# Attention beside the output projection: the order of softmax, scaling, scores and root within a step

## What was changed

VectorE's softmax is cut in three functions. Maximum and shift of the next batch move into the norm of the present tile: the maximum behind the aggregation of the statistics, the shift behind the reciprocal, both ahead of the scaling. TensorE computes the scores of the next batch behind the projection and ahead of the V product. ScalarE takes the root ahead of the copy of o in one step, that of batch 25, where the copy of o (of batch 24) is the first that needs the store of the chunk before; for that ScalarE has the first two pairs of steps written out and not only the first. In all other steps the root stays behind the copy.

```diff
@@ -350,12 +350,12 @@
     proj_done = sem("first_proj_done")
     root_ready = sem("first_root_ready")
 
-    def tail(eng, step):
+    def tail(eng, step, peel=1):
 
         def pair(i, last=False):
             step(i * 2, 0, False)
             step(i * 2 + 1, 1, last)
-        loop(eng, 0, EARLY // 2 - 1, pair)
+        loop(eng, 0, EARLY // 2 - 1, pair, peel=peel)
         pair(EARLY // 2 - 1, last=True)
 
     def sync(sp):
@@ -692,6 +692,11 @@
 
         act.wait_ge(eps_set, 1)
 
+        def take_first_root(t):
+
+            act.wait_ge(norm_step, t * NORM_STEPS + 5)
+            nc.scalar.activation(root[:], moments[:, 1:2], ACT.Sqrt, bias=eps[:]).then_inc(root_ready, 1)
+
         def step(t, u, last):
             b = t + TAIL
             exponentials(b)
@@ -705,13 +710,16 @@
                 take_x1t(t - 1, 1 - u)
             if last:
                 start["split_hi"](act, 0)
-            copy_o(b - 1)
+
+            stores_late = isinstance(t, int) and (b - 1) == (CHUNKS - 1) * BATCHES
+            if not stores_late:
+                copy_o(b - 1)
             if last:
                 copy_o(b)
-
-            act.wait_ge(norm_step, t * NORM_STEPS + 5)
-            nc.scalar.activation(root[:], moments[:, 1:2], ACT.Sqrt, bias=eps[:]).then_inc(root_ready, 1)
-        tail(act, step)
+            take_first_root(t)
+            if stores_late:
+                copy_o(b - 1)
+        tail(act, step, peel=2)
         take_x1t(EARLY - 1, 1)
         start["split_hi"](act, 1)
 
@@ -743,16 +751,21 @@
             dve.wait_ge(o_copied, b)
             nc.vector.transpose(o_turn[:], pv_ps[:]).then_inc(o_turned, 1)
 
-        def softmax(b, beside_v=None):
-
-            step = b * SOFTMAX_STEPS
+        def largest(b):
+
             dve.wait_ge(scores_done, b + 1)
             nc.vector.tensor_reduce(s_max[:], scores_ps[:], AX.X, ALU.max).then_inc(softmax_step, 1)
-            dve.wait_ge(softmax_step, step + 1)
+
+        def shift_scores(b):
+
+            dve.wait_ge(softmax_step, b * SOFTMAX_STEPS + 1)
             nc.vector.tensor_tensor(s_shift[:], scores_ps[:],
                                     s_max[:].unsqueeze(2).to_broadcast([P, QUADS, HEADS]),
                                     ALU.subtract).then_inc(softmax_step, 1)
 
+        def probabilities(b, beside_v=None):
+
+            step = b * SOFTMAX_STEPS
             dve.wait_ge(exp_done, b + 1)
             nc.vector.scalar_tensor_tensor(s_keep[:], scores_ps[:], threshold, s_exp[:],
                                            ALU.is_gt, ALU.mult).then_inc(softmax_step, 1)
@@ -774,7 +787,9 @@
 
         def iteration(chunk, it, split, att, before, x_changes):
             if att:
-                softmax(it - LAG)
+                largest(it - LAG)
+                shift_scores(it - LAG)
+                probabilities(it - LAG)
             for s in range(SLOTS):
                 if x_changes and s == SLOTS - 1:
                     split_x(chunk + 1)
@@ -813,7 +828,7 @@
             for n in range(4, KT):
                 split_wo(n)
 
-        def norm(t, u):
+        def norm(t, u, next_batch):
 
             at_step = t * NORM_STEPS
             dve.wait_ge(proj_done, t + 1)
@@ -828,8 +843,12 @@
                 nc.vector.bn_stats(stats[:, n, :], y_tok[u][:, n * 512:(n + 1) * 512]).then_inc(norm_step, 1)
             dve.wait_ge(norm_step, at_step + 3)
             nc.vector.bn_aggr(moments[:], stats[:]).then_inc(norm_step, 2)
+            if next_batch is not None:
+                largest(next_batch)
             dve.wait_ge(root_ready, t + 1)
             nc.vector.reciprocal(rstd[:], root[:]).then_inc(norm_step, 1)
+            if next_batch is not None:
+                shift_scores(next_batch)
             dve.wait_ge(norm_step, at_step + 6)
             nc.vector.tensor_scalar(y_tok[u][:], y_tok[u][:], moments[:, 0:1], rstd[:],
                                     ALU.subtract, ALU.mult).then_inc(norm_step, 1)
@@ -840,15 +859,17 @@
 
         def step(t, u, last):
             if last:
-                softmax(t + TAIL, lambda: start["split_lo"](dve, 0))
+                probabilities(t + TAIL, lambda: start["split_lo"](dve, 0))
             else:
-                softmax(t + TAIL, split_last_wo if isinstance(t, int) and t == 0 else None)
+                probabilities(t + TAIL, split_last_wo if isinstance(t, int) and t == 0 else None)
             turn_o(t + TAIL - 1)
             if last:
                 turn_o(t + TAIL)
             else:
                 split_o(t + 1, 1 - u)
-            norm(t, u)
+            norm(t, u, None if last else t + (TAIL + 1))
+        largest(TAIL)
+        shift_scores(TAIL)
         tail(dve, step)
 
     def tensor(pe):
@@ -931,7 +952,6 @@
         def step(t, u, last):
             b = t + TAIL
             first = isinstance(t, int) and t == 0
-            scores(b, b * SOFTMAX_STEPS)
             pe.wait_ge(o_ready, t + 1)
             if not isinstance(t, int) or t > 1:
 
@@ -946,7 +966,10 @@
                 project(t, u, range(0, 3))
                 turn_x1(t - 1, 1 - u)
                 project(t, u, range(3, KT), closes=True).then_inc(proj_done, 1)
+            if not last:
+                scores(b + 1, (b + 1) * SOFTMAX_STEPS)
             probs_by_v(b)
+        scores(TAIL, TAIL * SOFTMAX_STEPS)
         tail(pe, step)
         start["project"](pe, lambda: turn_x1(EARLY - 1, 1))
```

## What the kernel has to compute

```python
q, k, v = ((x @ W.T + b).reshape(B, S, 32, 32) for each of q, k, v)    # x: 2 x 1024 tokens, hidden 1024
scores = einsum('bshd,bsgd->bshg', q, k) / sqrt(32)    # among the 32 heads of one token
scores = where(scores > 0.001, scores, -inf)
o = einsum('bshg,bsgd->bshd', softmax(scores), v).reshape(B, S, 1024)
x = layernorm(x + o @ Wo.T + bo)                       # x1
...                                                    # feed-forward with ternary weights, rounding to int8
x = layernorm(x + ffn(x))
```

## Baseline

| | |
|---|---|
| median of 3 runs | 1995.71 us (1994.83 to 1996.07) |
| profiled execution, its own time | 1997.66 us |
| profiled execution, span | 1995.9 us |
| TensorE matmul (PE) busy | 1949.7 us, 98% |
| VectorE (DVE) busy | 1357.5 us, 68% |
| ScalarE (ACT) busy | 974.5 us, 49% |
| GpSimd (POOL) busy | 166.2 us, 8% |

### Profiler output for the unedited kernel

How to read it: one execution, slowest core, us unless ns; L and a number is a source line. 1 busy time by engine, 2 the same in 40 slices (tenths; PEclk the granted TensorE clock), 3 DMA queues, 4 the chain that set the end, 5 groups by cost and what they waited for, 6 DMA issues and landing times.

```text
span 1995.9 us, 28880 instructions
## 1 busy us (share of the span) xinstructions
PE 1949.7 (98%) x10376; PEld 1589.3 (80%) x10376; DVE 1357.5 (68%) x1879; ACT 974.5 (49%) x1278; POOL 166.2 (8%) x92
## 2 busy tenths in 40 slices
PE   8999999999999999999999999999999999999997
PEld 6878888888877777788888888888778888888885
DVE  3234677576578876887777777566987777776445
ACT  4335666566566751654444445222754444445222
POOL 0001111112123322000000002000000000002000
PEclk9999999999999999999999999999999999999999
DMA  6458457657676459311111113654321111114222
GB/s 202 143 174 278 127 173 237 191 191 222 181 229 225 157 156 300 127 64 42 63 61 44 63 42 94 226 157 152 141 97 51 63 42 63 45 39 171 73 71 86
DMA packets 210001, 262.62 MB, mean 132 GB/s; under 512 B 106640, under 2 KB 164112, under 8 KB 205968
## 3 DMA queue, kind: packets, MB, share of 16 engines
q1 hardware_dynamic: 209936, 261.76, 40.4%
HBM read 198.82 MB, written 62.91 MB: 131 GB/s over the span
## 4 chain that ended last, share of the span: by engine, by line
PE 82%; DVE 8%; ACT 3%; DMA 2%; SPq 2%; issue 2%; ACTq 0%; DVEq 0%
PE bank L2138 37%; PE tile_ps L861 25%; PE bank L2179 16%; PE bank L1174 1%; PE pv_ps L884 1%; PE scores_ps L873 1%; SPq L412 1%; DVE v_diag L737 1%; SPq L1194 1%; DVE s_lo L1712 1%; DMA w_raw<-in_w_qkv 1%; DMA x1t_scratch<-x_tok 1%; DMA o_raw<-o_scratch 0%; DMA o_scratch<-o_out 0%; DVE t_lo L1712 0%
## 5 line engine op out<-in xcount | busy, mean ns | idle before, releaser
L861 PE MATMUL tile_ps<-x_hi,w_hi 128*128 128x512 f32 x768 | 302.9, 394 | 9.5 <-DVE x_lo L722 9.3
L861 PE MATMUL tile_ps<-x_lo,w_hi 128*128 128x512 f32 x768 | 300.0, 391 | 0.0
L861 PE MATMUL tile_ps<-x_hi,w_lo 128*128 128x512 f32 x768 | 299.9, 390 | 0.0
L727 DVE TENSOR_TENSOR w_lo<-w_raw,w_hi 128x1024 fp32r<-128x1024 f32 x96 | 128.2, 1336 | 229.2 <-ACT w_hi L584 227.7
L2179 PE MATMUL bank<-inner,down_hi 128*128 128x512 f32 x704 | 226.8, 394 | 1.4 <-DVE down_lo L1712 1.4
L2179 PE MATMUL bank<-inner,down_lo 128*128 128x512 f32 x672 | 215.3, 392 | 0.0
L2138 PE MATMUL bank<-s_hi,t_hi 128*128 128x512 f32 x504 | 198.8, 395 | 3.3 <-issue 2.9
L2138 PE MATMUL bank<-s_hi,t_lo 128*128 128x512 f32 x504 | 197.7, 392 | 0.0
L2138 PE MATMUL bank<-s_lo,t_hi 128*128 128x512 f32 x504 | 196.0, 389 | 0.0
L861 PEld LDWEIGHTS tile_ps<-x_hi,w_hi 128*128 128x128 f32 x768 | 144.8, 188 | 44.7 <-DVE w_lo L727 7.7
L861 PEld LDWEIGHTS tile_ps<-x_hi,w_lo 128*128 128x128 f32 x768 | 144.7, 188 | 30.4
(11 more groups left out here) (175 smaller groups left out, 3724.0 us busy)
## 6 DMA issues: line engine op xcount, KB each, us to landing
w_raw<-in_w_qkv SPq DMA_DIRECT2D x96, 512.0 KB, 3.8
pair_raw<-in_w_gu SPq DMA_DIRECT2D x84, 512.0 KB, 4.3
qkv_scratch<-stage SPq DMA_DIRECT2D x96, 256.0 KB, 3.0
down_raw<-in_w_d SPq DMA_DIRECT2D x32, 704.0 KB, 4.1
q_in<-qkv_scratch SPq DMA_DIRECT2D x8, 1024.0 KB, 6.6
k_in<-qkv_scratch SPq DMA_DIRECT2D x8, 1024.0 KB, 9.0
v_in<-qkv_scratch SPq DMA_DIRECT2D x8, 1024.0 KB, 11.4
o_scratch<-o_out SPq DMA_DIRECT2D x16, 512.0 KB, 7.4
```

What stands on the lines that cost most here:

```text
L727: nc.vector.tensor_tensor(w_lo[s][:], w_raw[s][:], w_hi[s][:].bitcast(F32), ALU.subtract).then_inc(w_ready[s], 1)
L861: last = nc.tensor.matmul(tile_ps[s][:], w[s][:, k, :], x[:, k, :], start=(k == 0 and n == 0), stop=(k == KT - 1 and n == 2))
```

## Forecast, written ahead of the run

Beside attention, TensorE and nearly full VectorE share a step of about 14 us, with waits to fill. Savings of 4 + 1.5 + 2.2 + 1.5 - 1 = 8.2 us gave 1987.5 us, range 1984.0 to 1992.5.

## Measured

About level: a run takes 0.34% less time than it did.

The changed kernel takes 1989.58 us (median of 13 runs, 1985.97 to 1992.86), the kernel before 1996.45 us beside it (13 runs, 1994.53 to 1999.68). The ratio is 0.9966, its 95% interval 0.9959 to 0.9974: 6.9 us faster, of which the interval leaves 5 to 8. The profiled execution spans 1989.9 us where it spanned 1995.9, and TensorE's busy time is about what it was, 1948.1 us (1949.7): no work went away, waits did.

A forecast was written before the change was run, and what follows sets the result against it.

The forecast's parts named there:

- The stalled step: ScalarE's root stood behind the o copy awaiting a store; moving it saves 2.2 us wait, 1.5 restart, less 1 returned.
- slow restart: After their wait for the scaling, x1 transposes ran 1.97 us instead of 1.04; about 1.5 us of slow restart goes.
- The wait for the o transpose: TensorE's V products waited 5.9 us for VectorE's o transpose to empty their bank; scores moved ahead save 4 us.
- about 0.2 us of drain in each of eight steps goes too, 1.5 in all: TensorE, beside attention: about 0.2 us of drain disappears in each of eight steps, 1.5 us in all.
- The way to slower: Scaling about 1.0 us later, transposes 1 us earlier: nine steps lose 1.3 us each, 2004 us; slower overall: 0.07.

## Looking back

### Why the prediction came true, and which of its terms did not

The forecast was 8.2 us saved (1987.5 us); 6.9 us were measured (1989.58 us, ratio 0.9966). Direction and mechanism held, two of its terms were far off in size, and one cost was not in it. That the sum came near is partly luck, as the two errors in size nearly cancel.

**Main cause.** TensorE stopped waiting for VectorE beside attention: in the traces the ten steps there shrank by 6.6 us, from 151.67 to 145.04 us between the first and the last V product (probabilities times V, one at the end of each step), where the medians differ by 6.9 us. Of this 4.7 us come from the one step in which ScalarE's root had stood behind a copy of o that waited for a store (18.70 us from V product to V product before, 13.97 after); the other nine steps gave 1.9 us net.

**The stalled step: right in kind, sized too low.** The prediction put 2.2 us of wait and 1.5 of slow restart on it and took off 1 us because the next exponential still stands behind that copy, 2.7 in all. The slow restart is seen in the granted clock: from 652 to 656 us, behind the wait, it was 0.64 of full speed, a mean of its two levels (1.2 and 2.4 GHz), and 1.00 in the same stretch after. The late root had more ahead of it than the copy: the load of its table too, 1.28 us from 648.95, which with the root moved runs from 639.75, while ScalarE waits. With the root alone moved that step is 14.95 us and the next 14.64 (before 14.28), 3.4 us less for the two, 0.7 more than the term; the time is 1992.39 us, ratio 0.9982. In the whole change the step gave 4.7 and nothing came back in the next one (13.98 us), because the store is issued earlier: the early exponential lets ScalarE copy the x1 transposes earlier (at 624.55, before at 627.18), and the load and store queue goes on from there. The four stores are issued from 629.23 us, before from 632.24, and the copy of o begins at 645.08 instead of 647.81. With root and scores moved but the softmax left late, the copy of the x1 transposes is at 627.00 and the stores begin at 633.46. With the order alone, root behind the copy, that step is already 14.85 us, though the next is 16.06. So either half ends most of this stall; the times of the two halves alone, 1992.39 and 1992.26 us, say only that each is worth about half of the change.

**The wait for the o transpose: about right.** Of the 5.9 us that the V products waited for VectorE to empty their bank, the prediction counted 4 as saved. Without the stalled step and the one that lost to GpSimd the stretch gives 3.4 us, with what little the drain below gave: 1.9 in six steps (0.24 to 0.40 each), 2.33 in the last, which now holds no scores, less 0.86 in the first, which now holds two. VectorE had set the pace: with root and scores moved but the softmax left late, the undisturbed steps stay at 14.4 us; the time of that kernel, 1995.09 us (ratio 1.0002), shows no gain at all, since the root's gain (the stalled step is 14.44 us) is lost in its neighbours (15.62 and 15.96 us). With the whole change TensorE has no wait left in an undisturbed step and sets the pace itself.

**The step that failed: "about 0.2 us of drain in each of eight steps goes too, 1.5 in all".** Drain is here the gap in front of the product that follows the projection, over and above TensorE's wait. Only about half of it went; the rest moved in front of the scores. Before, the last projection pair began at 642.06 and the V product at 642.94, 0.88 us: 0.46 in which pairs follow each other, 0.25 of wait and 0.17 of drain. After, the pair began at 641.32 and the scores at 641.87, 0.55 us: no wait and 0.09 of drain, with the weight load of the scores idle for 0.36. This difference of 0.33 us is the whole gain of an undisturbed step (14.30 to 13.98), and 0.25 of it is the wait, which the term above has already. The drain gave 0.08 us a step; for eight steps that is about 0.6 us, an estimate from this one step, where 1.5 were counted.

**Not foreseen: GpSimd.** The prediction has no term for it. The new order moved the scaling of two steps onto GpSimd's addition of the bias. The scaling, 0.81 us, took 2.85 and 1.70 us there, ending 0.56 us behind the addition, and TensorE waited 1.69 us in the first of them; that step is 15.88 us, 1.5 more than the same step before (14.39) and 1.9 more than its neighbour (13.98). With the addition held back behind the probabilities every scaling takes 0.8 us and that step 13.98; with the addition put ahead of the scaling in every step, six scalings take 2.5 to 3.0 us and the kernel 1996.37 us, 5.5 above the changed kernel beside it. The Trainium skill, in "SBUF — State Buffer", section "Who interferes with whom", says that VectorE and GpSimd share a pair of ports, that the one which comes second waits for the whole instruction of the other, and that a `tensor_scalar`, which the scaling is, can be such an instruction. The trace agrees: the scaling that began 0.09 us behind the addition ended 0.57 us behind its end. Such meetings are not new with the change: before, the probabilities of the stalled step took 1.92 us, not 0.69, beside an addition; the V product of that step waited 0.45 us for VectorE, 0.2 more than its neighbours, and no larger share of the stall is shown to come from it. Holding the addition back did not pay in full here, as it then met the low part of o in the last step (2.13 us instead of 1.23) and a V product waited 0.95 us, and the step behind the formerly stalled one, whose o tile landed later, was 0.9 us longer: the stretch became 0.8 us shorter, and a gain in time is not shown (1988.27 us, ratio 0.9962, interval 0.9948 to 0.9975).

Summed in the trace: 4.7 for the stalled step and 3.4 for the other waits with their drain, less 1.5 for the step of the collision, is 6.6 us. The forecast had 2.7 for the stall, 4 for the waits, 1.5 for the drain and nothing for a collision. The stall gave 2.0 more than forecast, waits and drain 2.1 less; these two nearly cancel, and the collision makes the rest.

**The way to slower** that the prediction named, a scaling too late for the transposes, needed VectorE's addition of projection and x not to begin earlier. It did begin earlier: 2.14 us behind the last projection pair before (642.06 to 644.20), 0.66 after (641.32 to 641.98). The margin between scaling and transposes, 0.65 us before, is 0.5 to 1.2 us in the steps without a collision (1.14 where the stall had been); only beside GpSimd's addition is it used up.

**Open.** The time outside the stretch differs by up to 5 us from trace to trace (span less stretch, 1840.4 to 1845.5 us), and a span by itself says little: with the root alone moved it was 1989.4 us, with the whole change 1989.9. The two traces of the changed kernel have stretches of 145.04 and 144.59 us and both meet the collision; they are of runs of 1991.66 and 1991.92 us. Its runs lie between 1985.97 and 1992.86 us, and what sets those 6.9 us apart is not shown: none of the fastest was traced, and the collision's 1.5 us would not be enough.

### What to carry to other kernels

When two engines share a step, a hole of one is filled with profit only if that engine sets the pace; moving the other engine's work into its own wait merely moves the wait. Before counting a gap as saved, look at what the next instruction needs: the drain in front of it may come back in front of its successor. And when an order changes, list what runs beside each moved operation on the engine that shares its ports: a short operation can be held for all of a long one.

### What the runs showed of the hardware that had not been expected

Two more operations of VectorE, both with two operands in SBUF, are held by GpSimd's addition as the scaling is. In the changed kernel the probabilities (0.69 us) took 1.49 us beside an addition that ended at 664.44, themselves ending at 665.00; with the addition held back, the low part of o took 2.13 us instead of 1.23. It goes the other way too: in the kernel with root and scores moved but the softmax late, GpSimd's packing of q took 1.86 to 2.12 us instead of 1.11 where it began within VectorE's low part of o. Maximum and shift, which read the scores' bank, took 0.64 to 0.69 us in every step, also beside an addition.
